# Four-layer kernel on one core: the second layer's first three attention steps put ahead of its experts

## The chip, the core and the metric

The kernel runs on one core of a Trainium2 chip. Five engines work side by side, each through its own list of instructions, and wait for one another by semaphores: PE (TensorE, matmuls), DVE (VectorE), ACT (ScalarE), POOL (GpSimd) and SP (SyncE, which here only issues DMAs). Matmuls write to eight banks of PSUM; everything else lies in SBUF or in HBM. The metric is the device time of one execution in microseconds (us).

## The reference, cut to what matters

Four layers work on `x` of 4 x 512 tokens of 128 numbers. Each one normalises `x`, computes an attention-like term `s` and a mixture-of-experts term `g` from the same normalised rows, and adds `s * silu(g)`:

```python
    xn = _layernorm(x, axis=-1)
    s = _L1_attn_ref(xn, L1_attn_key, L1_attn_value, L1_attn_in_proj_weight, L1_attn_out_proj_weight)
    g = _silu(_L1_ffn_ref(xn, L1_ffn_gate_w, L1_ffn_gate_b, L1_ffn_W1, L1_ffn_b1, L1_ffn_W2, L1_ffn_b2))
    x = x + s * g
```

In the second layer (index 1 in the code) `s` is causal softmax attention with 16 heads of width 8, and `g` sums the two best of 8 experts for every token, each expert two matrices (128x512, 512x128) with biases and a ReLU between. The two terms don't depend on each other. The third layer has a gated recurrence and 16 small experts, the fourth causal attention again.

## The kernel before

Every engine has one function per stage, and the lists at the end of the file (from L2177) call these in order; the order of a list is the order of the engine. There is no scheduler.

In the second layer the stages are: routing on DVE; `send_rows` on POOL, 32 indirect DMAs that scatter the token rows into expert order in HBM (`rows_in`); `project_*`, which makes queries, keys and values for four batches and stores queries and keys, split into bf16 parts, to HBM (`q_rows`, `k_rows`, L1162 on SP); `experts1_*`; and `attend_*`.

`experts1_*` is a loop of two passes of five groups. A group is 4 x 128 rows, loaded by SP (L1651) into `rows4`, transposed on PE (L1675, `turn`), copied by ACT to `rowsT`; then for each tile of 128 rows PE multiplies by the expert's first matrix (L1684, `up`), DVE adds the bias (L1725), ACT applies the ReLU (L1761), and PE multiplies by the second matrix (L1691, `down`). DVE adds the second bias (L1719), and POOL stores the group (L1770) and waits until it has landed. Which expert a tile has is read at run time: `experts_of` (L1656) loads 20 numbers into registers of PE, DVE and ACT at the start of each pass, on PE after the first transposes. SP's first row loads wait for `f1_turned`, which PE raises by 4 when it enters `experts1_tensor`. At its end ACT waits until all ten stores have landed (`rows_stored[1]` at 160), as POOL does with its last store.

`attend_*` runs 16 units of work (four batches, four groups of four heads) as a pipeline of 19 steps. In step t PE makes the masked scores of unit t (part A, 11 "fills", L1283 to L1291) and DVE takes their row maxima (L1475); the maxima of unit t-1 go through POOL (three bf16 parts, L1234 to L1242), PE (a transpose, L1353), ACT (L1551) and an SP DMA of 12 KB into the stacked queries (part M, L1201); for unit t-2 PE makes the transposed scores less the maxima (part B, 10 "units", L1311 to L1333), ACT the exponentials (L1564) and PE the sums with the values in bank 7 (L1360); unit t-3 is divided and written out (part O). PE's first unit of part B waits for the DMA of part M one step earlier (`at_max_moved`). Steps 3 to 14 are a loop of four steps, the others are written out. A stack (one unit's queries and keys, 2 x 224 KB, L1171) is loaded by SP; the first four by `first_stacks_sync`. On POOL, `attend_gpsimd` also fetches the experts' rows back, three indirect DMAs a step, 32 in all, for DVE's `gate_vector` in step 16.

The fourth layer runs the same attention (`run` 1) with other work around it. There the first stacks are loaded inside `project_sync`, and the steps begin right after the projection.

`Region` hands out places of one big buffer, the arena. `prob`, the exponentials, lies where `f1` (the experts' `rowsT`, `hid`, `out4`) lies too, and `rows4` is the tile `squares`, which later holds the attention's output.

Of the kernel before, what the change touches and what calls it, by code (L numbers as in the profile page):

```python
# [12 lines left out]
P = 128  # L13
# [116 lines left out]
def build(nc, a, out, scratch):  # L130
    ctx = ExitStack()
    with ctx:
# [999 lines left out]

        def all_steps(eng, run):

            for t in range(3):
                yield Step(t, None, run)
            with eng.Fori(0, 3) as i:
                for t in range(3, 7):
                    yield Step(t, i, run)
            for t in range(15, GROUPS + 3):  # L1140
                yield Step(t, None, run)

        def project_sync(sp, run):
# [40 lines left out]
        def attend_sync(sp, run, steps):  # L1184
            load = stack_loader(sp)

            for n in range(2):
                sp.wait_ge(at_rows_stored[n], STORES * (2 * (run + 1) + 1))
            for st in steps:
                t = st.t  # L1190
                if st.turn is not None and t + 1 >= 4:
                    batch = sp.snap(st.turn + (t + 1) // 4)
                if 4 <= t + 1 < GROUPS:

                    sp.wait_ge(at_exp, st.count(NU * (t - 2), NU))
                    load((t + 1) % 4, batch if st.turn is not None else (t + 1) // 4)
                if st.has["M"]:
                    slot = (t - 1) % 4
                    first = stack_at(slot)[1]
                    sp.wait_ge(at_max_rows, st.count(t, 1))  # L1200
                    sp.dma_start(stack_q[shift_rows(slot), first:first + 4, :].rearrange("r h s -> r (h s)"), max_rows)\  # L1201
                        .then_inc(at_max_moved, 16)

        def values_of(pool, batch, slot):
# [16 lines left out]

        def attend_gpsimd(pool, run, fetches):
            OWN = 4

            for t in range(GROUPS + 3):
                st = Step(t, None, run)
# [238 lines left out]
        def attend_vector(dve, step, run, steps):  # L1465
# [27 lines left out]

            dve.memset(banks[:, 7, :], 0.0).then_inc(at_sums_zero, 1)

            for st in steps:
                if st.has["A"]:
                    stage_a(st, range(0, 8))
# [120 lines left out]

        f1 = Region(prob_at, LATE)  # L1620
        rows4 = squares.rearrange("p (n j) d -> p n j d", n=4)
        rowsT = f1("rowsT", [P, 2, 4, P])
# [37 lines left out]
        def experts1_tensor(pe):  # L1660

            pe.wait_ge(at_biased, BATCH + 2)

# [3 lines left out]
            with pe.Fori(0, PASSES[1]) as i:  # L1667
                def turn(n):
# [5 lines left out]
                    for j in range(4):  # L1674
                        ins = pe.transpose(banks[:, (0, 7)[n % 2], j * P:(j + 1) * P], rows4[:, n % 4, j, :], C["ident"])  # L1675
                    ins.then_inc(f1_turned, 1)
# [55 lines left out]
        def experts1_scalar(act):  # L1732
# [5 lines left out]
            with act.Fori(0, PASSES[1]) as i:  # L1738
                experts = experts_of(act, 1, 4 * GROUPS1 * i, 4 * GROUPS1)

                def rows_turned(n):
                    act.wait_ge(f1_turned, GROUPS1 * i + n + 5)
                    act.activation(rowsT[:, n % 2, :, :].rearrange("p j s -> p (j s)"), banks[:, (0, 7)[n % 2], :], ACT.Copy)\
                        .then_inc(f1_rowsT, 1)
# [433 lines left out]
        def _(sp):  # L2178
# [27 lines left out]
            sp.wait_ge(scratch_filled, SCRATCH_FILLED)  # L2206
            project_sync(sp, 0)
            experts1_sync(sp)
            first_stacks_sync(sp, 0)

            sp.wait_ge(rows_stored[1], 160)
            sp.dma_start(gru_all, a["gru"]).then_inc(f2_weights, 16)
            sp.dma_start(wgu_all, a["L2_gu"]).then_inc(f2_weights, 16)
            for n in range(2):
                sp.dma_start(wd_all[n * 64:(n + 1) * 64], a["L2_ffn_Wd"].rearrange("e f d -> f e d")).then_inc(f2_weights, 16)
            sp.dma_start(shared_w, a["L2_shared"]).then_inc(f2_weights, 16)
            sp.dma_start(shared_d, a["L2_ffn_Sd"].rearrange("(c p) d -> p c d", p=P)).then_inc(f2_weights, 16)
            attend_sync(sp, 0, all_steps(sp, 0))
            experts2_sync(sp)

# [13 lines left out]
        def _(pool):  # L2234
# [15 lines left out]
            send_rows(pool, 1)  # L2250
            project_gpsimd(pool, 0)
            experts1_gpsimd(pool)
            attend_gpsimd(pool, 0, fetch_rows(pool, 1, 10))
            norm_gpsimd(pool, 2)
# [6 lines left out]
            project_gpsimd(pool, 1)  # L2261
            attend_gpsimd(pool, 1, iter(()))
            experts3_gate_gpsimd(pool)

        @block.scalar
        def _(act):
# [6 lines left out]
            routing_scalar(act, 1)  # L2273
            project_scalar(act, 0)
            experts1_scalar(act)
            attend_scalar(act, 0, all_steps(act, 0))
            project_out_scalar(act, 0)
# [12 lines left out]
        def _(dve):  # L2290
# [10 lines left out]
            routing_vector(dve, step, 1)  # L2301
            project_vector(dve, step, 0)
            experts1_vector(dve)
            attend_vector(dve, step, 0, all_steps(dve, 0))
            mix_vector(dve, step, 1, lambda b: attention_s(dve, 0, b))
# [12 lines left out]
        def _(pe):  # L2318
# [8 lines left out]
            routing_tensor(pe, 1)  # L2327
            project_tensor(pe, 0)
            experts1_tensor(pe)
            attend_tensor(pe, 0, all_steps(pe, 0))  # L2330
            project_out_tensor(pe, 0)
# [89 lines left out]
```

## Time and profile before

| | |
|---|---|
| time, median of 3 runs | 1052.77 us (1051.01 to 1054.93) |
| the profiled execution | 1054.25 us, of which its span is 1052.6 us |
| PE busy | 782.4 us (74%) |
| DVE, ACT, POOL busy | 653.0 us (62%), 446.7 us (42%), 310.3 us (29%) |
| mean granted clock of PE | 0.837 of full speed |
| second layer's experts, first matmul to last | 296.8 to 385.1 us |
| second layer's attention, first matmul to the end of step 18 | 386.2 to 544.9 us |

Times in the rows are us from the start of the span. A busy engine is one with an instruction in it; issuing DMAs, registers and semaphores do not count. Idle time matters only on the engine that the others wait for, and the bracket at the end of a timeline row tells how long the engine was idle before it and what ended that.

### The profile page before, as it was taken

Reading aid. Unit: us, or ns where it says so; the run is one execution under the profiler, and the core shown is the slowest. Engines: PE = TensorE matmul, PEld = TensorE weight load, DVE = VectorE, ACT = ScalarE, POOL = GpSimd, SP = SyncE. Lnnn points to the kernel's source line nnn. Section 1 sums busy time; section 2 is a strip of 40 time slices with the busy share of each in tenths; the row PEclk is TensorE's granted clock in tenths of the full one; section 3 lists DMA queues with packets and bytes.
Section 4 is the critical chain, followed back from the end, with each engine's and each line's share of the span. In section 5 each row is a group of like instructions: output and inputs, shape, how many; then the busy total and the mean of one; then the engine's idle time right before and its main releaser. Section 6 shows DMA issues by size and latency. Waiting matters only on the chain.

```text
span 1052.6 us, 19028 instructions
## 1 busy us (share of the span) xinstructions
PE 782.4 (74%) x6304; PEld 521.6 (50%) x6305; DVE 653.0 (62%) x1135; ACT 446.7 (42%) x954; POOL 310.3 (29%) x450
## 2 busy tenths in 40 slices
PE   3868877245078997999976556879744799999985
PEld 3446544242078974555545336756433565555442
DVE  3612566857324356888854642455796978888678
ACT  3212222240044634777765103342244127777753
POOL 2511544327601013543101471176511111111001
PEclk9889999658579896999985777985675959999998
DMA  9943000003613325332100014221420552222001
GB/s 335 320 134 121 18 15 11 9 16 135 204 41 98 72 80 108 81 79 67 37 1 1 28 50 140 69 61 27 123 61 15 179 133 57 54 56 52 2 1 40
DMA packets 72305, 82.42 MB, mean 78 GB/s; under 512 B 9664, under 2 KB 55872, under 8 KB 72000
## 3 DMA queue, kind: packets, MB, share of 16 engines
q1 hardware_dynamic: 64736, 64.22, 21.3%
q0 software_dynamic: 7520, 17.58, 5.7%
q8 instruction: 27, 0.44, 0.2%
q14 instruction: 22, 0.18, 0.1%
HBM read 47.30 MB, written 34.08 MB: 77 GB/s over the span
## 4 chain that ended last, share of the span: by engine, by line
PE 50%; DVE 18%; issue 10%; POOL 8%; ACT 7%; DMA 4%; SPq 2%; ACTq 1%; DVEq 0%; POOLq 0%
POOL rows_in L803 7%; PE banks L1360 7%; PE banks L1311 5%; PE banks L1684 4%; PE banks L1283 3%; PE banks L1691 3%; PE banks L628 2%; PE banks L889 2%; PE banks L2126 2%; PE banks L1390 2%; ACT arena L1564 2%; PE banks L373 2%; PE banks L1827 2%; PE banks L1820 2%; PE banks L1288 2%
## 5 line engine op out<-in xcount | busy, mean ns | idle before, releaser
L1475 DVE TENSOR_REDUCE arena<-banks 128x1 f32<-128x384 f32 (+3 forms) x352 | 207.5, 636 | 48.9 <-PE banks L1291 45.8
L1564 ACT ACTIVATE arena<-banks 128x512 f32<-128x512 f32 x320 | 178.1, 596 | 77.3 <-PE banks L1333 76.7
L1283 PE MATMUL banks<-arena 56*128 56x384 bf16 (+3 forms) x512 | 131.0, 321 | 2.9 <-DVE arena L1475 1.2
L1311 PE MATMUL banks<-arena 56*128 56x384 bf16 (+3 forms) x512 | 118.9, 304 | 13.1 <-DMA arena<-arena 6.8
L803 POOL DMA_INDIRECT rows_in<-xn,slots x80 | 83.0, 1038 | 79.1 <-DVE slots L756 39.6
L1288 PE MATMUL banks<-masks 64*128 64x128 bf16 (+2 forms) x352 | 90.4, 257 | 0.0
L813 POOL DMA_INDIRECT arena<-rows_out,slots x80 | 81.8, 1023 | 22.3 <-issue 22.0
L1360 PE MATMUL banks<-arena 128*9 128x512 f32 (+3 forms) x1024 | 86.8, 434 | 0.0
L1333 PE MATMUL banks<-masks 64*128 64x256 bf16 (+1 forms) x320 | 79.6, 249 | 0.0
L1311 PEld LDWEIGHTS banks<-arena 56*128 56x128 bf16 x512 | 38.8, 94 | 77.5 <-ACT arena L1564 54.1
L1291 PE MATMUL banks<-masks 64*128 64x64 bf16 (+2 forms) x352 | 73.9, 210 | 0.0
L1725 DVE TENSOR_TENSOR arena<-banks,arena 128x512 f32<-128x512 f32 x40 | 27.7, 693 | 73.0 <-PE banks L1684 73.0
L1330 PE MATMUL banks<-masks 64*128 64x128 bf16 (+1 forms) x320 | 67.0, 209 | 0.0
L1234 POOL CAST arena<-arena 128x16 bf16<-128x16 f32 x32 | 6.3, 198 | 189.6 <-DVE arena L1475 189.6
L1684 PE MATMUL banks<-arena 128*128 128x128 f32 x320 | 46.7, 295 | 13.3 <-ACT arena L1748 6.8
L1684 PEld LDWEIGHTS banks<-arena 128*128 128x128 f32 x320 | 43.3, 211 | 14.0 <-ACT arena L1748 7.0
L1283 PEld LDWEIGHTS banks<-arena 56*128 56x128 bf16 x512 | 41.7, 99 | 14.2 <-DVE arena L1475 8.1
L245 POOL TENSOR_TENSOR rstd<-var,minus_half 128x4 f32<-128x4 f32 x16 | 18.0, 1127 | 102.0 <-DVE var L180 102.0
L253 PE MATMUL banks<-const,xn 128*128 128x128 f32 x64 | 17.6, 433 | 39.2 <-ACT xn L218 24.9
L1691 PE MATMUL banks<-arena 128*128 x320 | 41.9, 276 | 0.0
L1291 PEld LDWEIGHTS banks<-masks 64*128 64x128 bf16 x352 | 35.9, 102 | 11.3 <-issue 6.1
L1748 ACT ACTIVATE arena<-arena 128x512 f32 x40 | 24.3, 618 | 39.4 <-issue 39.4
(291 smaller groups left out, 1757.3 us busy)
## 6 DMA issues: line engine op xcount, KB each, us to landing
arena<-q_rows SPq DMA_DIRECT2D x32, 224.0 KB
arena<-k_rows SPq DMA_DIRECT2D x32, 224.0 KB
rows_out<-arena POOLq DMA_DIRECT2D x22, 256.0 KB, 3.1
arena<-in_L_ffn_W SPq DMA_DIRECT2D x16, 256.0 KB, 3.3
rows_in<-zeros SPq DMA_DIRECT2D x1, 3072.0 KB, 18.3
q_rows<-arena SPq DMA_DIRECT2D x8, 384.0 KB, 2.4
k_rows<-arena SPq DMA_DIRECT2D x8, 384.0 KB, 3.6
arena<-rows_in SPq DMA_DIRECT2D x12, 256.0 KB, 3.1
```

The source lines that it names most:

```text
L803: pool.indirect_dma_start(out=rows_in[layer], out_offset=bass.IndirectOffsetOnAxis(ap=slots[:, k, t:t + 1].bitcast(U32), axis=0), in_=xn[: ...
L813: pool.indirect_dma_start(out=fetched[layer][:, k, t, :], out_offset=None, in_=rows_out[layer], in_offset=bass.IndirectOffsetOnAxis(ap=slo ...
L1283: pe.matmul(banks[:, bank, g * length:(g + 1) * length], stack_q[rows_at, h, qt * P:(qt + 1) * P], stack_k[rows_at, h, 0:length], start=(g ...
L1288: pe.matmul(blocks[:, :, length - P:length], ident_half[half, 0, :], later_half[half, 0, 0:heads, :], start=False, stop=False)
L1291: pe.matmul(blocks[:, :, length - P // 2:length], ident_half[half, 1, :], later_half[half, 1, 0:heads, P // 2:P], start=False, stop=True). ...
L1311: pe.matmul(banks[:, bank, col:col + SEQ - kt * P], stack_k[rows_at, h, kt * P:(kt + 1) * P], stack_q[rows_at, h, kt * P:SEQ], start=start ...
L1333: pe.matmul(blocks, ident_half[half, 1, :], earlier_half[half, 1, 0:count, :], start=False, stop=True)\
L1360: ins = pe.matmul(banks[32 * e:32 * e + D1 + 1, 7, kt * P:SEQ], v_now[:, slot, kt, e, :], prob[:, e, col:col + SEQ - kt * P], start=(kt == ...
L1475: dve.tensor_reduce(neg_max[:, st.t % 2, qt, first:first + heads], banks[:, bank, 0:heads * length].rearrange("p (g l) -> p g l", g=heads) ...
L1564: act.activation(to, scores, ACT.Exp).then_inc(at_exp, 1)
L1684: ins = pe.matmul(banks[:, 1 + k % 4, c * P:(c + 1) * P], w1_now[:, k % 4, c * P:(c + 1) * P], rowsT[:, k // 4 % 2, k % 4, :], start=True, ...
L1691: ins = pe.matmul(banks[:, 5 + k // 4 % 2, (k % 4) * D:(k % 4 + 1) * D], hidT[:, k % 4, c * P:(c + 1) * P], w2_all[:, bass.ds(experts[k], ...
```

## The change

On every engine the call of `attend_*` for the second layer is split: steps 0 to 2 (`first_steps`) come ahead of `experts1_*`, steps 3 to 18 (`later_steps`) behind. On SP the first stacks are loaded before the experts' rows. The six loads of the third layer's weights (1 of 390 KB, 1 of 1024 KB, 2 of 512 KB, 1 of 256 KB, 1 of 128 KB) are issued in step 15 of the attention, behind that step's transfer of maxima, instead of ahead of all steps. The experts' work buffers lie behind `prob`, `rows4` is the tile `xn`, and the transposes use bank 0 alone, since bank 7 now holds sums across the experts. PE enters the experts when the first three steps have been read out. POOL gives the first three steps no fetches. ACT's and POOL's waits at the end of the experts are as before.

```diff
+        FIRST_STEPS = 3
+
+        def first_steps(run):
+            for t in range(FIRST_STEPS):
                 yield Step(t, None, run)
+
+        def later_steps(eng, run):
             with eng.Fori(0, 3) as i:
...
                     sp.dma_start(stack_q[shift_rows(slot), first:first + 4, :].rearrange("r h s -> r (h s)"), max_rows)\
                         .then_inc(at_max_moved, 16)
+                if run == 0 and t == GROUPS - 1:
+                    layer2_weights_sync(sp)
+
+        def layer2_weights_sync(sp):
+
+            sp.wait_ge(rows_stored[1], 160)
+            sp.dma_start(gru_all, a["gru"]).then_inc(f2_weights, 16)
+            sp.dma_start(wgu_all, a["L2_gu"]).then_inc(f2_weights, 16)
+            for n in range(2):
+                sp.dma_start(wd_all[n * 64:(n + 1) * 64], a["L2_ffn_Wd"].rearrange("e f d -> f e d")).then_inc(f2_weights, 16)
+            sp.dma_start(shared_w, a["L2_shared"]).then_inc(f2_weights, 16)
+            sp.dma_start(shared_d, a["L2_ffn_Sd"].rearrange("(c p) d -> p c d", p=P)).then_inc(f2_weights, 16)
...
-        f1 = Region(prob_at, LATE)
-        rows4 = squares.rearrange("p (n j) d -> p n j d", n=4)
+        f1 = Region(prob_at + 4 * 1280, LATE)
+        rows4 = xn.rearrange("p (n j) d -> p n j d", n=4)
...
-            pe.wait_ge(at_biased, BATCH + 2)
+            pe.wait_ge(at_max, NF * FIRST_STEPS)
+            pe.wait_ge(at_exp, NU * (FIRST_STEPS - 2))
+            pe.wait_ge(at_max_rows, FIRST_STEPS - 1)

             pe.sem_inc(f1_turned, 4)
...
-                        ins = pe.transpose(banks[:, (0, 7)[n % 2], j * P:(j + 1) * P], rows4[:, n % 4, j, :], C["ident"])
+                        ins = pe.transpose(banks[:, 0, j * P:(j + 1) * P], rows4[:, n % 4, j, :], C["ident"])
...
             project_sync(sp, 0)
+            first_stacks_sync(sp, 0)
+            attend_sync(sp, 0, first_steps(0))
             experts1_sync(sp)
-            first_stacks_sync(sp, 0)
...
-            attend_sync(sp, 0, all_steps(sp, 0))
+            attend_sync(sp, 0, later_steps(sp, 0))
...
             project_tensor(pe, 0)
+            attend_tensor(pe, 0, first_steps(0))
             experts1_tensor(pe)
-            attend_tensor(pe, 0, all_steps(pe, 0))
+            attend_tensor(pe, 0, later_steps(pe, 0))
```

On SP, between the projection's stores and the experts' row loads, this stood before (L1645 opens the loop of the two passes, L1651 loads a group of rows, L1171 a stack; the loads of the groups alternate with register work):

```order
L1162 DMA k_rows<-arena 128x512
L1645 UNCONDITIONAL_BRANCH [waits at_parts,rows_sent1]
L1645 ISA
L1651 ISA [waits f1_turned]
L1651 DMA squares<-rows_in 128x4x128
...
L1645 COMPARE_AND_BRANCH
L1171 DMA arena<-q_rows 56x4x512 [waits at_stacks_set,at_rows_stored0]
L1171 DMA arena<-k_rows 56x4x512
```

In the changed kernel SP has there (L1178 loads a stack, L1208 is the transfer of maxima, L1670 loads a group of rows):

```order
L1169 DMA k_rows<-arena 128x512
L1178 DMA arena<-q_rows 56x4x512 [waits at_stacks_set,at_rows_stored0]
L1178 DMA arena<-k_rows 56x4x512
...
L1208 DMA arena<-arena 3x4x512 [waits at_max_rows,at_rows_stored1,at_rows_stored0]
L1208 DMA arena<-arena 3x4x512 [waits at_max_rows]
L1664 UNCONDITIONAL_BRANCH [waits at_parts,rows_sent1]
L1664 ISA
L1670 ISA [waits f1_turned]
L1670 DMA xn<-rows_in 128x4x128
```

The stacks and the first two transfers of maxima have moved ahead of the row loads, which still wait for `f1_turned`.

On PE, at the end of step 2 and the start of the experts, the changed kernel has (L1379 are the sums with the values, L1696 the transposes of the rows, L1675 the register loads of `experts_of`, L1705 the first matrix):

```order
L1379 MATMUL banks<-arena 9x384 [waits at_exp]
L1379 MATMUL banks<-arena 9x384 x3
L1379 MATMUL banks<-arena 9x128 x4
L1688 UNCONDITIONAL_BRANCH [waits at_max_rows,at_max,at_exp,route_slots,f1_weights]
L1688 ISA
L1696 MATMUL banks<-const,xn 128x128 [waits loaded0]
L1696 MATMUL banks<-const,xn 128x128 x3
L1675 ISA
L1675 TENSOR_LOAD tile_expert
L1675 ISA x40
L1702 ISA
L1703 REGISTER_ALU [waits f1_rowsT]
```

Behind the last sums of step 2 now stand the wait for its readers, the transposes and the 40 register loads, in this order.

On SP, at the end of the attention's steps, the changed kernel has (the first L1208 is step 15's transfer of maxima, the last one step 16's):

```order
L1208 DMA arena<-arena 3x4x512 [waits at_max_rows]
L1216 DMA arena<-in_gru 128x780 [waits rows_stored1]
L1217 DMA arena<-in_L_gu 128x2048
L1219 DMA arena<-in_L_ffn_Wd 64x16x128 x2
L1220 DMA arena<-in_L_shared 128x512
L1221 DMA arena<-in_L_ffn_Sd 128x2x128
L1208 DMA arena<-arena 3x4x512 [waits at_max_rows]
```

Before, these six loads stood between the first stacks and the transfer of maxima of step 1; now they stand between those of steps 15 and 16.

## Rows read from the trace of the kernel before

**Rows 1.** What PE waited for, 236 to 300 us: total, times, longest

```profile
PE banks L1675 <- DMA squares<-rows_in: 31.8, 1, 31.8
```

**Rows 2.** Chain of work that ended last, from 285.9 us: start, us, what

```profile
285.93 0.03 SPq L1645
...
286.26 2.87 DMA squares<-rows_in
...
289.18 1.13 PE banks L1675 x4
...
296.84 3.78 PE banks L1684 x16
```

**Rows 3.** Timeline of SP, last stores of the projection: start, us, what

```profile
274.61 2.13 SPq L1162 DMA_DIRECT2D k_rows<-arena  x3
```

**Rows 4.** Timeline of SP in the fourth layer: first load of the first stack

```profile
840.50 0.64 SPq L1171 DMA_DIRECT2D arena<-q_rows  x1
```

**Rows 5.** Timeline of PE in the fourth layer: first matmul of steps 0 and 3

```profile
846.41 0.60 PE L1283 MATMUL banks<-arena 56*128 56x128 bf16 x4 [0.39 <-DVE logits L675]
...
870.51 0.39 PE L1311 MATMUL banks<-arena 56*128 56x512 bf16 x1
```

**Rows 6.** Timeline of ACT, between the experts' two passes

```profile
342.36 0.63 ACT L1748 ACTIVATE arena<-arena 128x512 f32 x1 [6.30 <-issue]
```

**Rows 7.** Timeline of PE: first matmul of step 0, last sums of step 2

```profile
386.23 0.39 PE L1283 MATMUL banks<-arena 56*128 56x128 bf16 x4 [1.10 <-DVE arena L1719]
...
415.27 1.05 PE L1360 MATMUL banks<-arena 128*9 128x384 f32 x16
```

**Rows 8.** What PE waited for, 380 to 420 us: total, times, longest

```profile
PE banks L1311 <- DMA arena<-arena: 6.8, 1, 6.8
```

**Rows 9.** Timeline of SP: first of the six weight loads

```profile
389.67 0.36 SPq L2212 DMA_DIRECT2D arena<-in_gru  x1
```

**Rows 10.** Chain of work that ended last: the transfer of step 1's maxima

```profile
399.20 7.88 DMA arena<-arena
```

**Rows 11.** Timeline of PE: first and fourth unit of step 15, first of step 17

```profile
516.57 0.39 PE L1311 MATMUL banks<-arena 56*128 56x512 bf16 x1
...
518.60 0.38 PE L1311 MATMUL banks<-arena 56*128 56x512 bf16 x1
...
532.77 0.39 PE L1311 MATMUL banks<-arena 56*128 56x512 bf16 x1
```

**Rows 12.** Timeline of ACT: step 15's first exponentials, maxima of steps 15 and 16

```profile
517.08 1.20 ACT L1564 ACTIVATE arena<-banks 128x512 f32<-128x512 f32 x2 [0.84 <-PE banks L1333]
...
520.72 0.57 ACT L1551 ACTIVATE arena<-banks 12x512 bf16<-12x512 f32 x1
...
528.67 0.57 ACT L1551 ACTIVATE arena<-banks 12x512 bf16<-12x512 f32 x1
```

**Rows 13.** Timeline of SP: transfers of maxima of steps 14 to 16, merged

```profile
512.92 17.04 SPq L1201 DMA_DIRECT2D arena<-arena  x3
```

**Rows 14.** Windows: length, busy PE, PEld, DVE, ACT, POOL, clock, DMA share, GB/s

```profile
390.00:400.00 10.00, 9.36 (x53) 5.25 (x52) 8.60 (x16) 0.59 (x1) 4.03 (x8) 0.56 0.98 215
...
474.86:483.22 8.36, 8.19 (x117) 4.39 (x118) 6.93 (x14) 6.31 (x12) 4.18 (x9) 1.00 0.33 82
...
508.31:516.68 8.37, 8.20 (x115) 4.38 (x115) 6.94 (x14) 6.30 (x12) 1.26 (x6) 1.00 0.23 56
```

**Rows 15.** Timeline of PE: its work after two long idle times

```profile
344.60 2.71 PE L1684 MATMUL banks<-arena 128*128 128x128 f32 x11 [6.79 <-ACT arena L1748]
...
544.24 0.64 PE L1390 MATMUL banks<-const,arena 128*128 128x128 f32 x4 [3.17 <-ACT arena L1571]
```

**Rows 16.** Windows of one us in which the granted clock changed

```profile
339.00:340.00 1.00, 0.00 (x0) 0.00 (x0) 0.00 (x0) 0.00 (x0) 0.75 (x1) 0.96 0.75 224
350.00:351.00 1.00, 1.00 (x10) 1.00 (x9) 0.21 (x1) 1.00 (x3) 0.00 (x0) 0.92 0.21 34
...
544.00:545.00 1.00, 0.64 (x4) 0.42 (x4) 0.08 (x1) 0.10 (x1) 0.00 (x0) 0.86 0.00 0
```

More of the change, by code:

```diff
@@ L1131, in count @@
                 return known if self.turn is None else known + self.turn * (4 * rate)
-        def all_steps(eng, run):
-            for t in range(3):
+        FIRST_STEPS = 3
+        def first_steps(run):
+            for t in range(FIRST_STEPS):
                 yield Step(t, None, run)
+        def later_steps(eng, run):
             with eng.Fori(0, 3) as i:
@@ L1141, in all_steps @@
                 yield Step(t, None, run)
+        def all_steps(eng, run):
+            yield from first_steps(run)
+            yield from later_steps(eng, run)
         def project_sync(sp, run):
@@ L1220, in project_gpsimd, with attend_gpsimd @@
                 values_of(pool, 0, slot)
-        def attend_gpsimd(pool, run, fetches):
+        def attend_gpsimd(pool, run, steps, fetches):
             OWN = 4
-            for t in range(GROUPS + 3):
+            for t in steps:
                 st = Step(t, None, run)
@@ L1491, in stage_o @@
                                   o[:, :, :, 0:D1], bcast(o_rec.unsqueeze(3), (P, BT, 4, D1)), ALU.mult).then_inc(at_o_read, 1)
-            dve.memset(banks[:, 7, :], 0.0).then_inc(at_sums_zero, 1)
             for st in steps:
+                if st.t == 0:
+                    dve.memset(banks[:, 7, :], 0.0).then_inc(at_sums_zero, 1)
                 if st.has["A"]:
@@ L1742, in rows_turned @@
                     act.wait_ge(f1_turned, GROUPS1 * i + n + 5)
-                    act.activation(rowsT[:, n % 2, :, :].rearrange("p j s -> p (j s)"), banks[:, (0, 7)[n % 2], :], ACT.Copy)\
+                    act.activation(rowsT[:, n % 2, :, :].rearrange("p j s -> p (j s)"), banks[:, 0, :], ACT.Copy)\
                         .then_inc(f1_rowsT, 1)
@@ L2207, in _ @@
             project_sync(sp, 0)
+            first_stacks_sync(sp, 0)
+            attend_sync(sp, 0, first_steps(0))
             experts1_sync(sp)
-            first_stacks_sync(sp, 0)
[L2211 to L2217, printed above, removed]
-            attend_sync(sp, 0, all_steps(sp, 0))
+            attend_sync(sp, 0, later_steps(sp, 0))
             experts2_sync(sp)
@@ L2251, in _ @@
             project_gpsimd(pool, 0)
+            attend_gpsimd(pool, 0, range(FIRST_STEPS), iter(()))
             experts1_gpsimd(pool)
-            attend_gpsimd(pool, 0, fetch_rows(pool, 1, 10))
+            attend_gpsimd(pool, 0, range(FIRST_STEPS, GROUPS + 3), fetch_rows(pool, 1, 10))
             norm_gpsimd(pool, 2)
@@ L2261, in _ @@
             project_gpsimd(pool, 1)
-            attend_gpsimd(pool, 1, iter(()))
+            attend_gpsimd(pool, 1, range(GROUPS + 3), iter(()))
             experts3_gate_gpsimd(pool)
@@ L2274, in _ @@
             project_scalar(act, 0)
+            attend_scalar(act, 0, first_steps(0))
             experts1_scalar(act)
-            attend_scalar(act, 0, all_steps(act, 0))
+            attend_scalar(act, 0, later_steps(act, 0))
             project_out_scalar(act, 0)
@@ L2302, in _ @@
             project_vector(dve, step, 0)
+            attend_vector(dve, step, 0, first_steps(0))
             experts1_vector(dve)
-            attend_vector(dve, step, 0, all_steps(dve, 0))
+            attend_vector(dve, step, 0, later_steps(dve, 0))
             mix_vector(dve, step, 1, lambda b: attention_s(dve, 0, b))
```

## The prediction

> **What bounds the kernel now.** I read what PE waits for, then the chain of waits around the second layer's experts, then the timelines of SP, PE and ACT where the moved steps stand and where they will stand. From the end of the projection PE has nothing to do for 31.8 us [rows 1]. The chain shows why: SP sees the last scatter landed at 285.93, loads the first rows at 286.26, PE transposes them from 289.18, and the first expert matmul comes at 296.84 [rows 2], because PE loads its registers in between. That idle time is what the moved steps can fill. At the other end PE starts step 0 at 386.23 and ends step 2 at 415.27 + 1.05 = 416.3 [rows 7]; 6.8 us of this is one wait for step 1's maxima [rows 8], whose transfer was issued at 399.20 and took 7.88 us [rows 10], behind six weight loads issued from 389.67 on [rows 9]. From step 3 on PE itself is the bound, busy 8.2 of the 8.36 us of a step [rows 14].
>
> **The first steps in their new place.** SP ends the projection's stores at 274.61 + 2.13 = 276.7 [rows 3] and now loads the stacks at once. The fourth layer has the same order: its first stack is issued at 840.50 [rows 4], and PE's first fill at 846.41 had waited for DVE, not for the stack [rows 5]. So the stack takes at most 5.9 us. From below, a load of 256 KB lands in 2.87 us [rows 2], and a stack is two loads with stores ahead of them: 280.2 at the earliest, 282.6 at the latest. I take 282.4, since the stores stand ahead in the queue in both layers. The fourth layer's steps 0 to 2 last 870.51 - 846.41 = 24.1 us [rows 5]; the same work, also begun by a PE that had been idle, ends here at 306.5.
>
> **Entering the experts.** PE raises `f1_turned` only when step 2 has been read out, and SP's row loads wait for that. The loads no longer run ahead under the scatter: they stand in line behind step 2. From SP's release to the transposes it was 289.18 - 285.93 = 3.25 us, from there to the first expert matmul 7.66 us [rows 2]; 306.6 + 3.25 + 7.66 = 317.5, where it was 296.84. The experts start **20.7 us later** (18.5 to 20.9 by the bounds of the stack). ACT loads registers too, 6.30 us [rows 6], and DVE likewise; both begin at the end of step 2 and lie under PE's 10.9 us. Without that cover, were ACT's two copies behind its registers later than PE, a us or so would be added.
>
> **What goes from behind the experts.** PE's steps 0 to 2 there, 416.3 - 386.23 = **30.1 us**, the wait of 6.8 us among them.
>
> **Step 3.** ACT and POOL still wait until the tenth store has landed. SP's weight load waited for the same and was issued at 389.67, 3.4 us after PE's first attention matmul [rows 7, 9]. In an undisturbed step ACT's first exponential begins 517.08 - 516.57 = 0.5 us after PE's first unit, and PE's fourth unit, which needs that exponential, 518.60 - 516.57 = 2.0 us after it [rows 11, 12]. Now the exponential (1.20 for two, so 0.6) ends 4.0 us into the step. PE loses 2.0 us, ACT is 2.9 us late; they take turns afterwards, so I take **2.4 us** (2.0 to 2.9). POOL's split of the maxima is released at the same moment and comes no later than that.
>
> **Step 15 to 17.** SP handles its list in order, so the six weight loads now stand ahead of step 16's maxima. ACT copies step 15's maxima until 520.72 + 0.57 = 521.3 [rows 12]; the transfer takes SP 0.7 us (for step 16 from 528.67 + 0.57 = 529.24 to 512.92 + 17.04 = 529.96 [rows 12, 13]), so the weights begin at 522.0. Before, it was 399.20 + 7.88 - 389.67 = 17.4 us from the first weight load to the landing of the maxima behind them [rows 9, 10]. That gives 539.4, and PE wants to begin step 17 at 532.77 [rows 11]: a wait of 6.6 us. But six fetches of POOL lay in that stretch, whose DMA share was 0.98, and none will in step 15: a step with three fetches has a share of 0.33, one without 0.23 [rows 14], which is 0.28 us of all DMA engines for each fetch and 1.7 us for six. I take 6.6 - 1.7 = **4.9 us**. From below: SP alone is held 399.20 - 389.67 = 9.5 us by the issues, until 531.5, and with 2.87 us to land the wait is 1.6 us. So the wait of 6.8 us isn't removed but moved to step 17, where PE, ACT and `gate_scalar` behind them are in order and nothing covers it.
>
> The Trainium skill, in "DMA: Bandwidth & Descriptors", section "Queues, rings and completion order", has each DMA engine go round-robin between the queues that have work. By it the fetches' turns fall to the weights, so it speaks for 4.9 us against the 6.6 us of the bare row; the trace holds no stretch with the weights alone.
>
> **The clock.** After 6.79 us of idleness PE took up work at 344.60 at the lower clock (1.2 of 2.4 GHz) and had the full one back in the slice from 350 [rows 15, 16]: 5.5 us at half speed, 2.7 us lost if PE alone is the bound. A wait of 4.9 us in step 17 will bring this on; part of that step is ACT's, so I take **2.0 us** (0 to 2.7). For the 2.0 us in step 3 the rows disagree: the 3.17 us before 544.24 left the clock at 1.00 until 544, but after PE's end at 337.8 it was already falling in the slice from 339 [rows 15, 16]. I take 0, with 2.7 as the bound.
>
> **Costed at nothing.** The transposes in one bank: each comes behind an `up` that has waited for ACT's copy of the bank; without that, ten copies would be added. The fetches three steps later: 32 at three a step from step 3 end in step 13, three steps ahead of `gate_vector`. The weights' later landing: their first reader is the third layer's shared expert, which comes after step 18. The new addresses of `rows4` and `f1`: same shapes and sizes.
>
> **Sum.** 20.7 - 30.1 + 2.4 + 4.9 + 2.0 = -0.1 us. The profiled execution took 1054.25 us, 1.65 more than its span and 1.5 more than the median of the runs shown; for such an execution I forecast 1054.2, for a median **1052.7 us: no change**. All bounds low give -8.0, all high +5.7.
>
> **Rivals.** About 0.5%, 5.3 us, is what a measurement here can tell from no change.
>
> *Step 16's maxima don't wait for the weights.* The transfer is 12 KB against 2.8 MB ahead of it; if it is served as soon as SP has issued it, the wait is 1.6 us and too short for the clock: 20.7 - 30.1 + 2.4 + 1.6 = -5.4 us, 1047.4, and 1045.2 with the stack at its early bound. Against it stands the one row of such a transfer, 7.88 us [rows 10]. For it: there fetches were in the way too.
>
> The Trainium skill, same page and section, says that completion on one issuing engine's queue isn't first in, first out, so a small transfer may land before a large one issued earlier; the row of 7.88 us does not agree with that here.
>
> *Slower: the clock falls in step 3.* Steps 3 and 4 need PE for 8.2 of 8.36 us [rows 14], so at half clock a whole step costs up to 8.2 us more. Place: PE's 2.0 us of idleness at the fourth unit of step 3, right after the 1.10 us before its first matmul [rows 7]. With one whole step at the lower clock: +8.1, 1060.9. From 10.8 us at the lower clock on it decides (5.4 us lost); the 5.5 us of rows 15 and 16 speak against so long a time.
>
> *The first steps don't fill the idle time.* If the stacks land only when the scatter is over, PE starts at 285.9 and the experts 24.2 us later: +3.4, 1056.2. Against it: SP's stores were served under the same scatter.
>
> **Chances.** The forecast 0.57 (its own range 1047.5 to 1058), the maxima unhindered 0.22, the clock 0.12, the late stacks 0.06, anything else 0.03. The range of 1045.5 to 1059.5 takes in the first rival and the bounds and leaves out most of the second. Faster by over 0.5%: 0.22 of the first rival and 0.03 of the forecast's lower end, 0.25. Slower: 0.12 of the clock and 0.04 of the others, 0.16. Within: 0.59.
>
> **What would show it.** PE's first fill of the second layer near 282, its first expert matmul near 317.5, with SP's row loads behind step 2; step 3 near 407, with PE idle 2 us at its fourth unit until ACT's first exponential; steps of 8.36 us; the weights issued near 515 (522.0 less 7.0, the sum up to there), step 16's maxima landed near 530.7, PE waiting for them about 5 us at the head of step 17, and a lower clock behind it. The forecast fails if the experts start much earlier than 315 (the register loads or the row loads hidden), if step 17 does not wait, or if the clock stays low after the experts.

## The result and the profile after

The changed kernel takes 1058.6 us (median of 6 runs, 1057.6 to 1059.6) where the kernel before took 1054.6 on the same chip: ratio **1.0041**, interval 1.0022 to 1.0060. It is 4.0 us slower by the medians, 4.3 by the ratio. The time lies in the range and under the 0.5% that the prediction took as the least that a measurement here can tell; but the interval is only 0.2% to either side and leaves out 1: "no change" was wrong.

The profiled executions give the same difference, 1058.55 for 1054.25. To see where it arises I cut both spans at the same work: the sixteen routing matmuls of the second layer (the chain's 16 pieces of L628), those of the third layer, and the GRU's first matmuls. The first chain is of the kernel before, the second of the changed one (start, us, what):

```profile
224.52 3.23 PE banks L628 x16
...
571.65 3.24 PE banks L628 x16
...
684.45 3.69 PE banks L1816 x8
```

```profile
225.66 3.23 PE banks L628 x16
...
574.20 3.24 PE banks L628 x16
...
688.37 3.69 PE banks L1837 x8
```

Up to the first cut nothing is changed, and yet 1.1 us are lost there; from the second to the third cut 1.4 us (114.17 for 112.80), and 0.4 us behind it. Between the first two cuts, where the change is, it is 348.54 for 347.13: only **+1.4 us** in this pair. Whether the rest is the change's doing was the first question for the experiments.

Inside that stretch, PE of the changed kernel (start, us, line, tiles, in brackets the idle time before and what ended it):

```profile
284.65 0.61 PE L1302 MATMUL banks<-arena 56*128 56x128 bf16 x4 [26.20 <-DMA arena<-k_rows]
...
307.56 1.05 PE L1379 MATMUL banks<-arena 128*9 128x384 f32 x16
...
311.96 0.66 PE L1696 MATMUL banks<-const,xn 128*128 128x128 f32 x4 [3.34 <-DMA xn<-rows_in]
...
319.88 3.77 PE L1705 MATMUL banks<-arena 128*128 128x128 f32 x16 [7.26 <-issue]
...
408.41 0.38 PE L1330 MATMUL banks<-arena 56*128 56x512 bf16 x1 [1.38 <-DVE arena L1740]
...
412.47 0.59 PE L1330 MATMUL banks<-arena 56*128 56x512 bf16 x1 [1.70 <-ACT arena L1583]
...
419.08 1.05 PE L1379 MATMUL banks<-arena 128*9 128x384 f32 x16
...
527.35 1.06 PE L1379 MATMUL banks<-arena 128*9 128x384 f32 x16
531.25 0.39 PE L1330 MATMUL banks<-arena 56*128 56x512 bf16 x1 [2.84 <-DMA arena<-arena]
```

Step 0 begins at 284.65, after PE has waited 26.20 us for the first stack, and step 2 ends at 308.6; the experts' first matmul comes 94.2 us after the first cut, where it was 296.84 - 224.52 = 72.3 [rows 2]. Step 3 lasts from 408.41 to 420.13, and step 17 begins with a wait of 2.84 us for step 16's maxima. The windows tell what the clock did at these two places (length, busy PE, PEld, DVE, ACT, POOL, clock, DMA share, GB/s):

```profile
411.00:412.00 1.00, 0.00 (x0) 0.00 (x0) 0.50 (x1) 0.18 (x1) 0.10 (x1) 1.00 0.01 0
412.00:413.00 1.00, 0.53 (x6) 0.36 (x7) 0.00 (x0) 1.00 (x3) 0.72 (x4) 0.76 0.00 0
413.00:414.00 1.00, 1.00 (x15) 0.53 (x11) 0.71 (x2) 1.00 (x3) 0.83 (x3) 0.50 0.00 0
...
415.00:416.00 1.00, 1.00 (x12) 0.53 (x6) 0.63 (x2) 0.86 (x2) 0.92 (x1) 0.53 0.24 66
...
531.00:532.00 1.00, 0.75 (x10) 0.43 (x14) 0.97 (x2) 0.24 (x1) 0.00 (x0) 1.00 0.01 2
532.00:533.00 1.00, 1.00 (x10) 0.15 (x10) 1.00 (x1) 0.84 (x2) 0.00 (x0) 0.50 0.00 0
```

At both, PE is full again and the clock is at its lower level, 1.2 GHz: for over 3 us in step 3, and from 532 on through the rest of attention (before it had been full until 544 [rows 16]). In step 3 PE's second wait is for ACT, whose first exponential comes 3.4 us after PE's first unit, behind the tenth store:

```profile
411.81 1.58 ACT L1583 ACTIVATE arena<-banks 128x512 f32<-128x512 f32 x3 [6.09 <-DMA rows_out<-arena]
```

SP's timeline shows why step 17 waits: its last transfer stands behind the six weight loads.

```profile
517.63 0.41 SPq L1216 DMA_DIRECT2D arena<-in_gru  x1
518.09 0.42 SPq L1217 DMA_DIRECT2D arena<-in_L_gu  x1
518.56 1.76 SPq L1219 DMA_DIRECT2D arena<-in_L_ffn_Wd  x2
520.36 3.02 SPq L1220 DMA_DIRECT2D arena<-in_L_shared  x1
523.42 1.80 SPq L1221 DMA_DIRECT2D arena<-in_L_ffn_Sd  x1
525.27 0.82 SPq L1208 DMA_DIRECT2D arena<-arena  x1
```

From the first load to PE's start it is 13.6 us, where the same order had taken 17.4 [rows 9, 10].

### The profile page after: what moved, and what is told of

The parts are those of the page before. It is cut to its first block, busy times and chain, and to the rows that moved or that the text cites. A ratio compares the mean times of both kernels' runs of the same rounds, so it can differ in the third digit from the quotient of the medians.

```text
span 1056.9 us, 19028 instructions
## 1 busy us (share of the span) xinstructions
PE 788.7 (75%) x6304; PEld 524.2 (50%) x6305; DVE 653.4 (62%) x1135; ACT 446.2 (42%) x954; POOL 310.3 (29%) x450
## 3 DMA queue, kind: packets, MB, share of 16 engines
q1 hardware_dynamic: 64736, 64.22, 20.9%
## 4 chain that ended last, share of the span: by engine, by line
PE 51%; DVE 21%; issue 9%; ACT 7%; POOL 5%; DMA 3%; SPq 2%; ACTq 1%; DVEq 0%; POOLq 0%
PE banks L1379 7%; PE banks L1330 5%; POOL rows_in L803 4%; PE banks L1302 4%; PE banks L1705 4%; PE banks L1712 3%; PE banks L628 2%; PE banks L889 2%; PE banks L2147 2%; PE banks L1409 2%; PE banks L1307 2%; ACT arena L1583 2%; PE banks L373 2%; PE banks L1848 2%; PE banks L1841 2%
## 5 line engine op out<-in xcount | busy, mean ns | idle before, releaser
L1302 PE MATMUL banks<-arena 56*128 56x384 bf16 (+3 forms) x512 | 133.6, 326 | 27.2 <-DMA arena<-k_rows 26.2
L1330 PE MATMUL banks<-arena 56*128 56x384 bf16 (+3 forms) x512 | 121.8, 310 | 11.6 <-ACT arena L1583 6.7
L1379 PE MATMUL banks<-arena 128*9 128x512 f32 (+3 forms) x1024 | 89.4, 445 | 0.0
L1746 DVE TENSOR_TENSOR arena<-banks,arena 128x512 f32<-128x512 f32 x40 | 27.7, 692 | 59.4 <-PE banks L1705 59.4
L1705 PE MATMUL banks<-arena 128*128 128x128 f32 x320 | 45.7, 291 | 14.2 <-issue 7.3
L1705 PEld LDWEIGHTS banks<-arena 128*128 128x128 f32 x320 | 42.2, 207 | 14.6 <-issue 7.5
L1570 ACT ACTIVATE arena<-banks 12x512 bf16<-12x512 f32 x32 | 18.3, 571 | 63.3 <-PE banks L1372 63.3
```

The lines of the kernel that those rows point to most:

```text
L1302: pe.matmul(banks[:, bank, g * length:(g + 1) * length], stack_q[rows_at, h, qt * P:(qt + 1) * P], stack_k[rows_at, h, 0:length], start=(g ...
L1330: pe.matmul(banks[:, bank, col:col + SEQ - kt * P], stack_k[rows_at, h, kt * P:(kt + 1) * P], stack_q[rows_at, h, kt * P:SEQ], start=start ...
L1379: ins = pe.matmul(banks[32 * e:32 * e + D1 + 1, 7, kt * P:SEQ], v_now[:, slot, kt, e, :], prob[:, e, col:col + SEQ - kt * P], start=(kt == ...
L1705: ins = pe.matmul(banks[:, 1 + k % 4, c * P:(c + 1) * P], w1_now[:, k % 4, c * P:(c + 1) * P], rowsT[:, k // 4 % 2, k % 4, :], start=True, ...
```

## The experiments

Unless a diff says otherwise an edit is to the changed kernel. "Stretch" is the time between the two sets of L628 matmuls in that kernel's profiled execution; it, step 3 and step 17's wait are in us. Times are medians beside the kernel before on the same chip.

| kernel | us | ratio (interval) | stretch | step 3 | step 17's wait |
|---|---|---|---|---|---|
| before, two executions | | 1 | 347.1, 345.2 | 8.3 | 0 |
| changed, two executions | 1058.6 | 1.0041 (1.0022 to 1.0060) | 348.5, 351.4 | 11.7, 13.3 | 2.8, 3.2 |
| weights behind step 16's maxima | 1052.5 | 0.998 (0.9966 to 0.9993) | 343.1 | 13.2 | 0 |
| only that, in the kernel before | 1049.7 | 0.9955 (0.9938 to 0.9971) | 340.5 | 8.3 | 0 |
| before, weights ahead of step 16's maxima | 1055.1 | 1.0004 (0.9993 to 1.0015) | 346.7 | 8.3 | 2.8 |
| step 17's wait filled | 1055.4 | 1.0008 (0.9995 to 1.002) | 345.7 | 11.7 | 3.5 |
| weights behind step 16's maxima, step 3 freed | 1047.4 | 0.9928 (0.9908 to 0.9949) | 340.2 | 8.6 | 0 |
| weights ahead of step 3's entries | 1062.4 | 1.0074 (1.0059 to 1.0089) | 352.2 | 11.7 | 0 |

**Is the rest chance?** Both kernels once more.

> The kernel before, a second execution. In the first pair of traces the changed kernel is 1.1 us late where nothing is changed yet (the second layer's norm sends its sixteen matmuls at 225.66 for 224.52), and takes 1.5 us longer in the third layer's experts (from their first register-ready matmuls to the GRU's first: 45.9 for 44.5). Theory 'chance': these are differences of one execution from another, so that this one differs from the first in one of them by 0.5 us or more. Theory 'change': they belong to the program, so that this one repeats 224.5 and 44.5 within 0.2 us.

> The changed kernel, a second execution, for the same question. Theory 'chance': 225.66 or 45.9 differ by 0.5 us or more. Theory 'change': both repeat within 0.2 us. By both the terms of the second layer repeat: experts' first matmul 94.2 us after those sixteen matmuls, step 17 waits 2.8 us and runs at the lower clock behind it.

Before, second execution: L628 at 226.14 for 224.52, and from the third layer's routing to the GRU 111.85 for 112.80. Changed, second execution: 225.65 for 225.66, but 112.95 for 114.17. Over the fourteen traces of this study the first cut lies anywhere from 224.5 to 226.9, with both orders spread over that: chance. The third layer's piece varies by 1 us within a program too; but the four traces of the old order have 111.9 to 113.0 there, the ten of the new 112.9 to 114.4, so about 1 us may belong to the change. That stays open: nothing there is edited, and no experiment was aimed at it.

The stretch between varies by 2.0 us between the two executions before and by 2.8 us between the two after. The means are 346.15 and 349.95: **+3.8 us**, most of the 4.3 that the timing gives. But 1.0 of these 3.8 comes from the kernel before: in its second execution the granted clock is at 1.00 again for some 7 us behind the attention, and the work behind step 16 takes 36.4 us for the 38.8 of its first. Beside the first execution alone the mean of the two changed ones is +2.8 us. One pair of traces couldn't have told this.

**The place of the weights.** Two kernels; in the second only the weights differ from the kernel before.

```
-                if run == 0 and t == GROUPS - 1:
+                if run == 0 and t == GROUPS:
                     layer2_weights_sync(sp)
```

> The changed kernel with the six weight loads one step later, behind the transfer of step 16's maxima, so that no transfer stands behind them. Theory 'queue': the wait of 2.8 us at the head of step 17 and the lower clock behind it (4.1 us) are both made by the weights' place in SP's list; both go, 1058.5 - 6.9 = 1051.6 us beside a kernel before of 1054.4, ratio 0.997. Rival 'clock anyway': the clock would fall in steps 17 and 18 also without the wait, since the end of attention thins out PE's work; then only 2.8 us go, 1055.7, ratio 1.001. Rival 'late weights': loaded a step later they are waited for by the third layer's shared expert; then PE shows a new wait on them there.

> The kernel before with only this one move: the six weight loads behind the transfer of step 16's maxima; the experts stay ahead of all steps. It has the wait of 6.8 us in step 2 removed and nothing else. Theory 'sum': steps 0 to 2 behind the experts then cost 30.1 - 5.0 = about 25 us, 1054.4 - 5 to 6.8 = 1047.6 to 1049.4, ratio 0.993 to 0.996, and the move of the three steps itself, measured against this kernel with the weights placed alike, is a loss: their 25 us are bought with 21.9 us of a later start and 3.3 us in step 3. Rival 'the split gains': the wait goes to another transfer or load, the ratio stays at 1.00, and the split is worth its 25 us.

The first comes at 0.998, between the two numbers for "queue" (0.997) and "clock anyway" (1.001), nearer to the first. Its trace decides: no wait at the head of step 17 and 38.80 us from the end of step 16 to the third layer's routing, as before (38.82, in its second execution 36.44), where the changed kernel has 45.79 and 45.53. So wait and slow clock cost 6.7 us or more and belong to the weights' place; nothing waits for the weights later. It would have been faster still, had step 3 not taken 13.2 us in this trace.

The second kernel confirms the "sum": steps 0 to 2 behind the experts take 23.4 us instead of 30.1, ratio 0.9955. It beats the first by 2.6 us in the trace and 0.25% in time: with the weights placed alike **the move of the three steps is itself a loss**, as long as step 3 is slow.

The same move in the kernel before, but to the place that the change gives the weights (`t == GROUPS - 1`):

> The kernel before with only the weight loads moved, and to the place that the change gives them: ahead of step 16's maxima. Theory 'queue': the wait of 6.8 us in step 2 goes and comes back at the head of step 17, about 2.8 us with about 4 us of lower clock behind it, though no step has moved: time as before, ratio 0.998 to 1.002, 4 to 6 us above the same kernel with the weights a step later. Rival 'the split makes it': step 17 waits only because the changed order meets it; then this is as fast as the kernel with the weights behind step 16's maxima, ratio 0.9955.

```profile
525.23 1.05 PE L1372 MATMUL banks<-arena 128*9 128x384 f32 x16
529.07 0.60 PE L1323 MATMUL banks<-arena 56*128 56x512 bf16 x1 [2.78 <-DMA arena<-arena]
```

"Queue" holds: the wait left step 2 and stands in step 17, with no step moved, and its first matmul takes 0.60 us instead of 0.39, at the lower clock. Ratio 1.0004.

**Wait or clock in step 17.** The wait stays, but PE is given matmuls to do in it, whose results nobody reads:

```
+        FILLERS = 44
...
+                if run == 0 and st.t == GROUPS + 1:
+                    pe.wait_ge(at_max, NF * GROUPS)
+                    for _ in range(FILLERS):
+                        pe.matmul(banks[:, 0, 0:P], identb, identb, start=True, stop=True)
```

> The changed kernel with 44 matmuls of 128 columns, whose results nobody reads, on PE at the head of step 17, where it waits for 2.8 us. Theory 'idleness lowers the clock': PE is busy through the wait, the granted clock stays at 1.00 in step 17, and the 4.1 us come back while the landing of the maxima stays where it is: ratio 1.000 against the kernel before (1.004 without the filling). Rival 'the clock falls anyway at the end of attention': nothing comes back, ratio 1.004 or, with the filling in the way, more.

```profile
528.72 2.63 PE L1417 MATMUL banks<-masks 128*128 128x128 bf16 x44
532.26 0.39 PE L1331 MATMUL banks<-arena 56*128 56x512 bf16 x1 [0.91 <-DMA arena<-arena]
```

```profile
532.00:534.00 2.00, 1.74 (x18) 0.80 (x19) 1.97 (x2) 1.09 (x2) 0.00 (x0) 1.00 0.00 0
534.00:536.00 2.00, 1.58 (x15) 0.85 (x13) 0.40 (x1) 1.97 (x5) 0.00 (x0) 1.00 0.00 0
```

The maxima land no earlier (3.5 us after step 16's end), but the clock stays at 1.00, and the ratio goes from 1.0041 to 1.0008: 3.5 us come back, for matmuls that compute nothing. It was PE's idleness that cost the clock, and in step 17 the clock (3.5 to 4.1 us) is dearer than the wait itself (2.8 to 3.2).

**Step 3.** On top of the weights behind step 16's maxima, ACT no longer waits for the tenth store at the end of the experts, and POOL splits the maxima that step 3 needs ahead of the experts:

```
-            act.wait_ge(rows_stored[1], 160)
...
-            attend_gpsimd(pool, 0, range(FIRST_STEPS), iter(()))
+            attend_gpsimd(pool, 0, range(FIRST_STEPS), iter(()), ahead=FIRST_STEPS)
...
+            if ahead is not None:
+                split(Step(ahead, None, run))
```

> The changed kernel with the weights behind step 16's maxima and, in addition, step 3 freed from the tenth store: ACT's wait for it is left out (the tiles it guarded lie elsewhere now) and POOL splits step 2's maxima ahead of the experts. In three traces step 3 took 11.7, 13.3 and 13.2 us from its first unit, an undisturbed one 8.4. Theory 'clock after the wait': with ACT and POOL on time PE doesn't wait at its fourth unit, the clock stays at 1.00, step 3 takes 8.4 to 9: 4 to 5 us less than with the weights alone moved, ratio 0.994. Rival 'clock anyway': PE's work is thin at the end of the experts and it waits 1.4 us for DVE at the head of step 3; the clock falls without the fourth unit's wait, step 3 takes 11 or more, ratio 0.996 or above.

```profile
409.77 0.38 PE L1336 MATMUL banks<-arena 56*128 56x512 bf16 x1 [1.37 <-DVE arena L1746]
...
413.72 0.33 PE L1336 MATMUL banks<-arena 56*128 56x384 bf16 x1 [0.17 <-ACT arena L1589]
...
417.28 1.06 PE L1385 MATMUL banks<-arena 128*9 128x384 f32 x16
```

Step 3 takes 8.6 us, with 1.00 as the granted clock throughout, and the ratio falls by 0.52%, 5.5 us. "Clock after the wait" holds; the 1.4 us for DVE alone do not lower it. The move of the three steps is then no loss any more, and no clear gain either: the stretch is 340.2 us for 340.5 in the kernel before with the weights placed alike, and the two intervals overlap.

**The weights where they were, ahead of step 3's entries in SP's list.**

> The changed kernel with the weights back where they were in relation to the attention's steps: behind the experts, ahead of step 3's entries in SP's list. Theory 'queue': what stands behind them now is the stack of step 4 and the maxima of step 3. SP is released by the tenth store about 3.4 us into step 3, is held some 9.5 us by the issues, and the stack lands 6 to 8 us after that: PE waits 7 to 9 us at the head of step 4 with a lower clock behind it, while step 17's 6.9 us go. Ratio 1.005 to 1.009. Rival 'a small load passes the weights': the stack lands with its issue, PE waits 3 us or less, ratio 0.999 to 1.001.

```profile
431.22 0.60 PE L1328 MATMUL banks<-arena 56*128 56x512 bf16 x1 [10.14 <-DMA arena<-arena]
```

"Queue" again, in time (1.0074) and place; the wait is 10.1 us, more than I had expected, and it is for step 3's maxima, issued at 421.69, 9.5 us before PE could go on. The stack issued ahead of them was not what came last.

**A better version.** The remaining kernels add to the one with step 3 freed, each to the one ahead of it: the first four row loads behind the stacks; the 20 registers of PE, ACT and DVE ahead of step 0; stacks 1 to 3 held back until stack 0 has landed; the second pass's registers early as well. Not in the cut: the loop over the experts' two passes is written out, on SP from the first of these kernels on, on PE, ACT and DVE from the second.

```
             first_stacks_sync(sp, 0)
+            experts1_first_sync(sp)
             attend_sync(sp, 0, first_steps(0))
...
+            first = first_experts(pe)
             attend_tensor(pe, 0, first_steps(0))
-            experts1_tensor(pe)
+            experts1_tensor(pe, first)
...
                 load(slot, 0)
+                if run == 0 and slot == 0:
+                    sp.wait_ge(at_loaded[0], 32)
...
+            return [experts_of(eng, 1, 4 * GROUPS1 * i, 4 * GROUPS1) for i in range(passes)]
```

> The kernel with step 3 freed (ratio 0.9928), and in addition the experts' first four row loads issued by SP right behind the first stacks, when the scatter has landed, and no longer behind step 2. Theory 'the row load is on the path': the 3.3 us that PE waits for rows between step 2 and the first transposes go; the register loads behind them stay. Ratio 0.9895 to 0.990. Rival 'the register loads cover it': ACT and DVE are as late as PE, the first expert matmul comes where it came, ratio 0.9925; or the row loads hold the maxima of step 1 up, and the gain is given back in step 2 or 3.

Ratio 0.9909 (0.9888 to 0.9929), 1044.8 us. PE no longer waits for rows, and the first expert matmul comes 91.4 us after the cut instead of 95.0: the row load was on the path. The 2 us in time are less than the 3.6 in the trace, within the two intervals.

> In addition PE, ACT and DVE load the registers of the experts' first pass (20 each) ahead of step 0, where PE has waited 26 us for the stacks in every trace of the changed order. Theory 'entering costs 11.3 us': from the end of step 2 to the first expert matmul it was 3.3 us of rows and 7.9 us of transposes and registers; about 3 us are left for transposes and ACT's two copies, so 8 us go against the kernel with step 3 freed: ratio 0.985. Rival 'they only move': DVE ends the projection at about 277 and has 7 us until the first maxima; if its 20 loads or ACT's take longer, step 0 starts later by what they take over that, and the ratio stays above 0.988.

```profile
310.18 0.63 PE L1709 MATMUL banks<-const,xn 128*128 128x128 f32 x4 [0.33 <-DVE arena L1500]
311.50 2.05 PE L1718 MATMUL banks<-arena 128*128 128x128 f32 x16 [0.69 <-ACT arena L1777]
```

Ratio 0.9831 (0.9808 to 0.9853), 1036.0 us, 10 us less than with step 3 freed where 8 were expected. From the end of step 2 to the first expert matmul it is now 1.7 us, and step 0 starts no later. The clock gives 1.7 us of this: the first sixteen expert matmuls take 2.05 us at the full clock, where they took 3.77 behind 6.7 us of idleness with step 3 freed. The written-out loops were not tried alone; where the loop turns, between the passes, PE's wait goes only from 6.97 to 6.45 us with them.

> The kernel with rows and registers early (ratio 0.983), and SP holds back the loads of stacks 1 to 3 until stack 0 has landed. In every trace of the changed order step 0 began 58.9 to 59.7 us after the sixteen matmuls of the second layer's routing, 1.1 to 1.8 us later than forecast, with the DMA engines busy throughout. Theory 'its own followers': the first stack shares the engines with the six loads issued behind it; alone it lands 1.5 to 2.5 us earlier, step 0 begins at 56.5 to 57.5, ratio 0.981. Rival 'the scatter': POOL's scatter takes the engines; step 0 begins at 58.5 or later, and the later stacks may now be waited for in step 1; ratio 0.983 or above.

Ratio 0.9824 (0.981 to 0.9838). Step 0 begins 58.5 us after the cut for 59.0, so the followers cost half a microsecond at most, not two; in the next kernel, with the same hold, it begins at 59.4, and even the half is not sure. What makes the stack later than forecast is not settled; POOL's scatter is what is left, and that was not tried alone.

> In addition PE and ACT load the registers of the experts' second pass ahead of step 0 too, and DVE in fours between the tiles of the first pass, so that none is left between the passes, where PE waited 6.45 us. Theory: about 2 us are left there for transposes and ACT's copies, as at the entry of the first pass: 4 us less, ratio 0.979 with what the first stack gives, 0.981 without. Rival: 40 loads on PE and ACT take longer than the idle time ahead of step 0, which then begins later; or DVE's loads slow the first pass; the gain is under 1 us.

Ratio **0.9747** (0.9728 to 0.9765), 1027.4 us for 1053.5: 26 us faster than before. PE's wait between the passes falls from 6.5 to 0.7 us (the kernel ahead, then this one):

```profile
355.71 3.63 PE L1720 MATMUL banks<-arena 128*128 128x128 f32 x16 [6.48 <-ACT arena L1784]
```

```profile
351.57 2.05 PE L1720 MATMUL banks<-arena 128*128 128x128 f32 x16 [0.69 <-ACT arena L1782]
```

The gain is 8 us by the timing and 6 by the traces (from the cut to step 3 164.1 for 170.1 us), more than the 4 expected. The expectation had left out the clock: in the kernel ahead it is at its lower level from 352 to 359, here it stays at 1.00 across the passes.

What these gains owe to the changed order is not shown. The weights' place alone gives some 5 us in the old order too, and the registers stood on PE's path there as well, behind the rows [rows 2] and between the passes [rows 6, 15]; no kernel with early registers and the old order was run.

## Why the prediction was wrong

The terms, forecast and measured (first and second trace of the changed kernel, each from its own L628, against the first trace of before; sums from the unrounded numbers):

| term | forecast | measured |
|---|---|---|
| experts start later | +20.7 | +21.9, +22.9 |
| experts themselves | 0 | -0.9, -0.4 |
| steps 0 to 2 go from behind | -30.1 | -30.1 |
| step 3 | +2.4 | +3.4, +5.0 |
| wait in step 17 | +4.9 | +2.8, +3.2 |
| clock behind it | +2.0 | +4.1, +3.5 |
| sum | -0.1 | +1.4, +4.2 |

**The step that failed is the clock in step 3: "I take 0, with 2.7 as the bound".** ACT came 3.4 us into the step, as forecast, and PE waited 1.7 us at the fourth unit for the 2.0 forecast. But over 3 us at 1.2 GHz in the first trace, and over 6 in the second (the row below), made it +3.4 and +5.0:

```profile
416.00:418.00 2.00, 2.00 (x18) 0.94 (x18) 1.12 (x2) 1.81 (x4) 1.39 (x3) 0.50 0.12 33
```

It is no chance: in all five traces with both waits the clock fell there, and the step took 11.7 to 13.3 us. The row that I took as one without a fall was misread: behind its 3.17 us the clock is at 0.86 in the slice from 544 [rows 16] and at 0.50 in the next, so both rows have a fall and differ only in how soon it comes. And here PE had just waited 1.4 us for DVE. The rival "the clock falls in step 3" described the mechanism at its place; its price, a whole step at the lower clock, was too high. The Trainium skill, "TensorE: Matmul & The Clock Gate", Part 1 on the clock gate, says that the same kernel meets the change of clock at different points in different runs; the two values of step 3, for the same waits of 1.4 and 1.7 us, agree.

**The entry was mis-sized by 1.2 to 2.2 us, above the upper bound of 20.9.** Forecast and first trace, from the first cut: step 0 at 57.9 and 59.0, steps 0 to 2 24.1 and 24.0, rows 3.25 and 3.35, first matmul 7.66 and 7.92. The miss is mostly the stack: 6.6 us from its issue to PE's first fill, where the fourth layer's bound was 5.9. The bound came from a place without a scatter; that the scatter is the reason is not shown.

**Step 17 came out at 6.7 to 7.0 us for a forecast of 6.9 by luck: two errors cancel** (and beside the second execution before, it is 2.4 us more). The wait was shorter: weights and maxima took 13.6 us and not 15.7. In the four traces without fetches beside the weights it is 13.6 to 14.2 us, in three with them 17.4, 15.8 (the second execution before) and 18.7 (weights ahead of step 3's entries, a stack among them): the fetches cost something, but the one row of 17.4 was a long one, and their share is not settled. The Trainium skill's "DMA: Bandwidth & Descriptors", section "Queues, rings and completion order", has each engine take turns between queues; the direction agrees (15.8 to 18.7 us with fetches, 13.6 to 14.2 without), the size had to be measured. The clock cost about twice its forecast and more than its bound of 2.7. The bound came from a place where the full clock was back after 5.5 us of work [rows 15, 16]; here it was not back in the first trace after 12 us, 532 to 544, in which PE's busy share was 1.00, and came back after 9 us in the second. Why it stays down longer here is not shown.

**What held:** the length of the three steps in their new place, the row loads behind step 2, the steady steps (8.37 us), the wait moved and not removed, what was costed at nothing. The rival "step 16's maxima don't wait" is refuted by four kernels: with weights ahead of them, maxima were waited for 2.8 to 3.5 us in step 17 and 10.1 us in step 4, and PE could go on only 6 us or more after SP had begun to issue them (525.27 to 531.25 in the first trace).

## What to carry to other kernels

Work moved into an engine's idle time fills it only from the moment when its own inputs are there: of 31.8 us of idleness PE still spent 26.2 waiting for the moved steps' first stack, and the 24 us of steps ran on past its end. What the later work needs (here rows and registers) then comes behind them, unless it is loaded ahead too. The kernel that does all this is 26 us faster, but how much of that needs the move was not tried. A small transfer that PE will need belongs ahead of large loads in the same list, and a wait on PE is to be priced with the clock behind it, which in step 17 cost more than the wait of 3 us. Where effects of 0.3% are compared, one pair of traces misleads: cut them at common work and look at several.

## What the runs showed of the hardware

- Two short waits with 2.4 us of work between them (1.4 and 1.7 us) were followed by 3 to 7 us at the lower clock, in all five traces that have them; the first alone, in the kernel with step 3 freed, was not. The second alone was not run. 44 matmuls that nobody needed kept the clock at 1.00 through the 3.5 us at step 17.
- Reading 20 values into registers held PE about 7.3 us (in the changed kernel) and DVE 8.7 us (here in the last kernel); it shows in the profile only as "issue":

```profile
284.78 0.48 DVE L1523 MEMSET banks<- 128x512 f32 x1 [8.66 <-issue]
```

- The scatter lands later with the stacks beside it: between 270 and 290 us one of its pieces took 4.6 us (median) from issue to landing in the changed kernel for 2.8 before, and SP's wait for its end was over 66.4 us after the first cut in the kernel with rows early, for 61.4 before [rows 2]. There this was hidden under the moved steps.
